# Softmax division of the 64-wide heads moved from the values to the probabilities, two head pairs per value job

### What does this kernel compute?

```python
# L1 cross attention, H=16 heads of 64
q = (x @ Wq).reshape(B, 256, 16, 64); k = (ctx @ Wk)...; v = (ctx @ Wv)...
attn = softmax(einsum('bhid,bhjd->bhij', q, k) * 64 ** -0.5)
x = x + einsum('bhij,bhjd->bhid', attn, v).reshape(B, 256, 1024) @ Wo + bo
# L1 FFN, E=8 experts of 64, top 2 of the sigmoid gates
h = gelu(einsum('bsd,edh->bseh', x, W1) + b1)
y = einsum('bseh,ehd->bsed', h, W2) + b2
x = x + einsum('bse,bsed->bsd', gate_full, y) + gelu(x @ Ws1 + bs1) @ Ws2 + bs2
```

### What was edited?

The probabilities of each 64-wide pair are now divided before they are turned: head a of the pair by GpSimd (`da`, one instruction over 128x512), head b by VectorE (`db`, two of 128x256). Their transposes wait for the division instead of for the exponentials. The spreading of the inverses on GpSimd, their transposes on TensorE, their copy on ScalarE and the multiplication on VectorE go. One `vo` job holds the values of two pairs (a whole bank) and ScalarE copies it out, 32 jobs instead of 64. The job `wb1` goes: the turned gate weights are written into eight spare rows of `fT`'s last chunk and `b2` into the same rows of the shared expert's weights, so that the shared product adds the bias; it waits for `w1T`, and its Gelu writes 64 rows instead of 128. All tables are new.

```diff
-                def r1_part(p, n):      # GpSimd
-                    pool.wait_ge(inv_ready, plan.inverses["r1", p, n])
...
-                    nc.gpsimd.tensor_copy(inv_wide[:, p % 2].rearrange("p t (a e) -> p t a e", a=2),
-                                          inv[:, slot_of("P", p, n)].rearrange("p a t -> p t a").unsqueeze(3).broadcast_to([P, T, 2, HD1])).then_inc(inv_wide_ready, 1)
+                def da_part(p, n):
+                    g = slot_of("P", p, n)
                     pool.wait_ge(inv_ready, plan.inverses["r1", p, n])
+                    nc.gpsimd.tensor_tensor(probs[:, g, 0], probs[:, g, 0], inv[:, g, 0].unsqueeze(2).broadcast_to([P, T, S]), ALU.mult).then_inc(divided[0], 1)
...
-                def i1_part(p, n):      # ScalarE
-                    of = arrived("vo", p, n)
...
-                    nc.scalar.activation(invT[:, p % 2, :], of[:, S:2 * S], ACT.Copy).then_inc(invT_ready, 1)
+                def vo_part(c, n):
+                    of = arrived("vo", c, n)
+                    if c == 0 and n >= 1:
+                        act.wait_ge(*was_filled("o1", 0, n - 1))
+                    copy_out(o1T[:, 2 * c:2 * c + 2, :], of.rearrange("p (c s) -> p c s", c=2))
...
-                        ins = nc.scalar.activation(fT[:, c, :], of[:, (c % 2) * S:(c % 2 + 1) * S], ACT.Gelu, bias=b1_1[:, c:c + 1], scale=1.0)
+                        rows = P if c < CF else F1
+                        ins = nc.scalar.activation(fT[0:rows, c, :], of[0:rows, (c % 2) * S:(c % 2 + 1) * S], ACT.Gelu, bias=b1_1[0:rows, c:c + 1], scale=1.0)
...
+                def db_part(p, n):      # VectorE
+                    g = slot_of("P", p, n)
+                    dve.wait_ge(inv_ready, plan.inverses["r1", p, n])
+                    for t in range(T):
+                        ins = nc.vector.tensor_scalar(probs[:, g, 1, t, :], probs[:, g, 1, t, :], inv[:, g, 1, t:t + 1], None, ALU.mult)
+                    ins.then_inc(divided[1], 1)
...
-                def vo_part(p, n):
-                    of = arrived("vo", p, n)
...
-                    dve.wait_ge(invT_ready, plan.closed["i1", p, n])
-                    read(nc.vector.tensor_tensor(o1T[:, p, :], of[:, 0:S], invT[:, p % 2, :], ALU.mult))
...
                 def ta_part(p, n):      # TensorE
-                    pe.wait_ge(probs_ready, plan.exps["e1", 2 * p, n])
+                    pe.wait_ge(divided[0], plan.divided["da", p, n])
                     turn_probs(("ta", p, n), probs[:, slot_of("P", p, n), 0])
                 def tb_part(p, n):
-                    pe.wait_ge(probs_ready, plan.exps["e1", 2 * p + 1, n])
+                    pe.wait_ge(divided[1], plan.divided["db", p, n])
...
-                def vo_part(p, n):
-                    pe.wait_ge(inv_wide_ready, plan.wide["r1", p, n])
-                    to = open_job("vo", p, n)
-                    for t in range(T):
-                        nc.tensor.transpose(to[:, S + t * P:S + (t + 1) * P], inv_wide[:, p % 2, t], ident[:])
+                def vo_part(c, n):
+                    to = open_job("vo", c, n)
                     for name in ("ta", "tb"):
-                        pe.wait_ge(*was_read(name, p, n))
-                    for k in range(T):
-                        for a in range(2):
-                            h = 2 * p + a
-                            ins = nc.tensor.matmul(to[a * HD1:(a + 1) * HD1, 0:S], v1[:, k, h * HD1:(h + 1) * HD1], turned_tile(("e1", h, n))[:, k, :],
-                                                   start=k == 0, stop=k == T - 1)
+                        pe.wait_ge(*was_read(name, 2 * c + 1, n))
+                    for half in range(2):
+                        for k in range(T):
+                            for a in range(2):
+                                h = 4 * c + 2 * half + a
+                                ins = nc.tensor.matmul(to[a * HD1:(a + 1) * HD1, half * S:(half + 1) * S], v1[:, k, h * HD1:(h + 1) * HD1],
+                                                       turned_tile(("e1", h, n))[:, k, :], start=k == 0, stop=k == T - 1)
...
                 def shared_part(_, n):
                     pe.wait_ge(*was_read("f", CF // 2, n))
+                    pe.wait_ge(*was_read("w1T", 0, n))
                     token_major(("shared", 0, n), D, [(fT[:, CF, :], w2_1[:, E, :])])
```

More of the change, by code:

```diff
@@ L64 @@
            "xaT": SOFT, "q1": SOFT, "o1": ELEM, "xfT": SOFT, "gate1": SOFT, "f": SOFT, "g": ELEM,
-           "w1T": ELEM, "wb1": ELEM, "shared": ELEM}
+           "w1T": ELEM, "shared": ELEM}
 FIRST_TURN = 2
@@ L102 @@
-    "pool": """
[L103 to L107, removed]
+        ctxT:0:0 warm:30:0 ctxnT:0:0 v0x:0:0 xT:0:0 k0x:0:0 q0x:0:0 sx:0:0 ctxnT:0:1 warm:26:1 tx:0:0 xT:0:1 vx:0:0 o0x:0:0 k1:0:0 k0x:0:1 warm:24:2
@@ new lines @@
+        srcT:0:0 q0:0:0 k0:0:0 q0x:0:1 q_scores:0:0 v0:0:0 k1:1:0 ctxT:0:1 v0x:0:1 mt:0:0 k_scores:0:0 k1:2:0 q_scores:1:0 v0o:0:0 k1:3:0 mt:1:0
+        k_scores:1:0 v1:0:0 q_scores:2:0 v0o:1:0 ot:0:0 v1:3:0 mt:2:0 k_scores:2:0 q_scores:3:0 v0o:2:0 ot:1:0 mt:3:0 k_scores:3:0 ot:2:0 sx:0:1
+        v1:2:0 v0o:3:0 ot:3:0 tx:0:1 o0nT:0:0 vx:0:1 o0:0:0 v1:1:0 o0x:0:1 warm:28:3 srcT:0:1 x1T:0:0 q0:0:1 k0:0:1 gate0:0:0 v0:0:1 q_scores:0:1
+        h:0:0 h:1:0 h:2:0 mt:0:1 k_scores:0:1 h:3:0 q_scores:1:1 v0o:0:1 w0T:0:0 y:0:0 mt:1:1 h:4:0 k_scores:1:1 wb0:0:0 y:1:0 y:2:0 y:3:0
@@ new lines @@
+        q_scores:2:1 y:4:0 h:6:0 h:7:0 h:5:0 y:6:0 ot:0:1 mt:2:1 v0o:1:1 k_scores:2:1 y:7:0 y:5:0 q_scores:3:1 v0o:2:1 ot:2:1 ot:1:1 warm:6:4 mt:3:1
+        warm:8:5 k_scores:3:1 ctxT:0:2 ctxnT:0:2 xaT:0:0 xT:0:2 q1:0:0 v0o:3:1 s1:0:0 ot:3:1 s1:1:0 o0nT:0:1 q1:1:0 q1:2:0 o0:0:1 k0x:0:2 v0x:0:2
+        s1:2:0 q0x:0:2 q1:3:0 tb:0:0 ta:0:0 s1:3:0 ta:1:0 x1T:0:1 tb:1:0 gate0:0:1 h:0:1 sx:0:2 tb:2:0 h:2:1 h:1:1 ta:2:0 vo:0:0 s1:4:0 tb:3:0 ta:3:0
+        s1:5:0 vo:1:0 w0T:0:1 tx:0:2 y:0:1 h:4:1 y:1:1 wb0:0:1 s1:6:0 y:4:1 tb:4:0 ta:4:0 h:5:1 s1:7:0 ta:5:0 vx:0:2 y:2:1 h:6:1 tb:5:0 h:3:1 o0x:0:2
@@ new lines @@
+        ta:6:0 vo:2:0 tb:6:0 y:6:1 y:3:1 h:7:1 srcT:0:2 ta:7:0 y:5:1 q0:0:2 tb:7:0 k0:0:2 y:7:1 v0:0:2""",
+    SOFT: """
+        ctxT:0:0 v0x:0:0 k0x:0:0 ex:0:0 tx:0:0 srcT:0:0 k0x:0:1 k1:0:0 k0:0:0 v0:0:0 k1:1:0 ctxT:0:1 v0x:0:1 e0:0:0 e0:1:0 e0:2:0 e0:3:0 k1:2:0
+        v0o:0:0 k1:3:0 e0:4:0 e0:5:0 e0:6:0 e0:7:0 v1:0:0 v0o:1:0 e0:8:0 e0:9:0 e0:10:0 e0:11:0 v1:3:0 v0o:2:0 e0:12:0 e0:13:0 e0:14:0 e0:15:0 ex:0:1
+        v0o:3:0 v1:2:0 tx:0:1 o0nT:0:0 v1:1:0 srcT:0:1 x1T:0:0 k0:0:1 h:0:0 v0:0:1 h:1:0 pick0:0:0 e0:0:1 e0:1:1 e0:2:1 e0:3:1 h:2:0 h:3:0 v0o:0:1
+        e0:4:1 e0:5:1 h:4:0 e0:6:1 e0:7:1 h:6:0 h:7:0 h:5:0 v0o:1:1 e0:8:1 e0:9:1 e0:10:1 e0:11:1 v0o:2:1 e0:12:1 ctxT:0:2 e0:13:1 xaT:0:0 e0:14:1
+        e0:15:1 q1:0:0 v0o:3:1 o0nT:0:1 e1:0:0 q1:1:0 e1:1:0 q1:2:0 e1:2:0 k0x:0:2 e1:3:0 v0x:0:2 q1:3:0 e1:4:0 ta:0:0 ta:1:0 x1T:0:1 e1:5:0 e1:6:0
+        e1:7:0 h:0:1 pick0:0:1 h:2:1 h:1:1 ex:0:2 vo:0:0 ta:2:0 ta:3:0 e1:8:0 e1:9:0 vo:1:0 e1:10:0 tx:0:2 e1:11:0 h:4:1 ta:4:0 h:5:1 e1:12:0 e1:13:0
+        ta:5:0 h:6:1 h:3:1 e1:14:0 e1:15:0 ta:6:0 vo:2:0 h:7:1 srcT:0:2 ta:7:0 k0:0:2 v0:0:2""",
@@ new lines @@
+    ELEM: """
+        moments_ctx:0:0 moments_x:0:0 normal_x:0:0 moments_m1:0:0 normal_ctx:0:0 moments_x:0:1 ctxnT:0:0 normal_m1:0:0 xT:0:0 normal_x:0:1 q0x:0:0
+        moments_ctx:0:1 mx:0:0 normal_ctx:0:1 moments_m1:0:1 dx:0:0 normal_m1:0:1 ctxnT:0:1 xT:0:1 vx:0:0 o0x:0:0 moments_src:0:0 normal_src:0:0
+        q0:0:0 q0x:0:1 m0:0:0 m0:1:0 m0:2:0 m0:3:0 mt:0:0 m0:4:0 m0:5:0 m0:6:0 m0:7:0 mt:1:0 m0:8:0 m0:9:0 m0:10:0 m0:11:0 mt:2:0 ot:0:0 m0:12:0
+        m0:13:0 m0:14:0 m0:15:0 mt:3:0 ot:1:0 ot:2:0 mx:0:1 moments_ctx:0:2 dx:0:1 ot:3:0 vx:0:1 o0:0:0 moments_ln1:0:0 o0x:0:1 moments_src:0:1
+        finish_ln1:0:0 normal_src:0:1 q0:0:1 gate0:0:0 m0:0:1 m0:1:1 m0:2:1 m0:3:1 moments_x:0:2 mt:0:1 pick0:0:0 m0:4:1 m0:5:1 m0:6:1 m0:7:1 mt:1:1
+        normal_x:0:2 w0T:0:0 y:0:0 wb0:0:0 moments_m1:0:2 y:1:0 normal_m1:0:2 y:2:0 normal_ctx:0:2 y:3:0 m0:8:1 m0:9:1 y:4:0 m0:10:1 m0:11:1 mt:2:1
+        y:6:0 ot:0:1 y:7:0 y:5:0 m0:12:1 m0:13:1 m0:14:1 m0:15:1 moments_ln2:0:0 mt:3:1 finish_ln2:0:0 moments_xa:0:0 ot:1:1 ot:2:1 normal_xa:0:0
+        ctxnT:0:2 xT:0:2 ot:3:1 m1:0:0 m1:1:0 m1:2:0 m1:3:0 o0:0:1 moments_ln1:0:1 r1:0:0 db:0:0 finish_ln1:0:1 r1:1:0 q0x:0:2 m1:4:0 tb:0:0 m1:5:0
+        db:1:0 m1:6:0 m1:7:0 tb:1:0 r1:2:0 db:2:0 gate0:0:1 tb:2:0 mx:0:2 pick0:0:1 r1:3:0 db:3:0 tb:3:0 m1:8:0 m1:9:0 dx:0:2 m1:10:0 w0T:0:1 m1:11:0
+        y:0:1 y:1:1 wb0:0:1 r1:4:0 db:4:0 r1:5:0 db:5:0 y:4:1 tb:4:0 m1:12:0 m1:13:0 m1:14:0 m1:15:0 vx:0:2 y:2:1 r1:6:0 db:6:0 tb:5:0 o0x:0:2
+        moments_src:0:2 normal_src:0:2 r1:7:0 tb:6:0 y:6:1 db:7:0 y:3:1 y:5:1 q0:0:2 tb:7:0 y:7:1 moments_ln2:0:1""",
@@ new lines @@
+    "pool": """
+        moments_x:0:0 moments_ctx:0:0 moments_m1:0:0 moments_x:0:1 xb:0:0 moments_ctx:0:1 moments_m1:0:1 moments_src:0:0 x1b:0:0 masked_q:0:0 xb:0:1
```

(88 more changed lines are left out.)

112 lines of the change are left out of this document (22 added, 90 removed).

### What did one profiled run look like?

How to read it: one execution, slowest core, us unless ns; L and a number is a source line. 1 busy time by engine, 2 the same in 40 slices (tenths; PEclk the granted TensorE clock), 3 DMA queues, 4 the chain that set the end, 5 groups by cost and what they waited for, 6 DMA issues and landing times.

```text
span 773.5 us, 16351 instructions
## 1 busy us (share of the span) xinstructions
PE 736.3 (95%) x5788; PEld 543.4 (70%) x5788; DVE 509.0 (66%) x1620; ACT 453.5 (59%) x1250; POOL 147.9 (19%) x284
## 2 busy tenths in 40 slices
...
DMA packets 18287, 9.50 MB, mean 12 GB/s; under 512 B 8656, under 2 KB 17376, under 8 KB 18208
## 3 DMA queue, kind: packets, MB, share of 16 engines
...
## 4 chain that ended last, share of the span: by engine, by line
PE 80%; DVE 11%; ACT 5%; issue 2%; POOL 1%; ACTq 1%; DMA 1%; DVEq 0%; POOLq 0%
PE ring L1044 16%; PE scores L1070 8%; PE ring L1116 8%; PE ring L1230 8%; PE ring L1052 8%; PE ring L1142 8%; DVE maxima L801 5%; PE scores L1093 5%; PE scores L1108 4%; PE ring L1031 3%; PE ring L1161 3%; PE ring L1210 2%; PE ring L1136 2%; DVE acc L974 2%; ACT probsT L621 1%
## 5 line engine op out<-in xcount | busy, mean ns | idle before, releaser
L606 ACT ACTIVATE probs<-scores,neg_max 128x256 f32<-128x256 f32 x272 | 126.4, 479 | 22.3 <-DVE neg_max L791 15.8
L801 DVE TENSOR_REDUCE maxima<-scores 128x2 f32<-128x512 f32 x128 | 79.6, 683 | 45.7 <-PE scores L1093 45.0
L791 DVE TENSOR_REDUCE neg_max<-scores 128x2 f32<-128x512 f32 x136 | 91.2, 678 | 20.1 <-PE scores L1070 18.8
L621 ACT ACTIVATE probsT<-scores 128x512 f32<-128x512 f32 x128 | 67.2, 604 | 44.7 <-PE scores L1108 44.6
L1116 PE MATMUL ring<-ident,probs 128*128 128x128 f32 x544 | 79.4, 276 | 0.2 <-DVE acc L974 0.2
L1116 PEld LDWEIGHTS ring<-ident,probs 128*128 128x128 f32 x544 | 62.5, 141 | 16.8 <-issue 9.9
L673 ACT ACTIVATE hT<-ring,b 128x256 f32<-128x256 f32 x128 | 53.7, 475 | 33.5 <-PE ring L1044 33.4
L570 POOL COPY inv_wide<-inv 128x256 f32<-128x256 f32 x64 | 25.7, 402 | 247.6 <-DVE inv L826 218.4
L1070 PE MATMUL scores<-k1T,q 64*128 64x256 f32 x512 | 69.4, 397 | 2.5 <-ACT probsT L621 2.3
L1142 PE MATMUL ring<-probsT,v 128*64 128x256 f32 x512 | 69.4, 392 | 0.0
L1230 PE MATMUL ring<-w,hT 128*128 128x128 f32 x512 | 67.1, 280 | 0.0
...
## 6 DMA issues: line engine op xcount, KB each, us to landing
...
```

The lines of the kernel that those rows point to most:

```text
L606: ins = nc.scalar.activation(probs[:, g, a, t, :], score_bank[plan.banks[exp]][:, t, :], ACT.Exp, bias=neg_max[:, g, a, t:t + 1], scale=1. ...
L621: nc.scalar.activation(turned_tile(("e0", h, n)), score_bank[h % PER][:], ACT.Exp, scale=1.0).then_inc(probs_ready, 1)
L791: nc.vector.tensor_reduce(neg_max[:, g, a, :], score_bank[plan.banks[exp]][:], axis=AXIS_X, op=ALU.max, negate=True).then_inc(max_ready, 1)
L801: nc.vector.tensor_reduce(maxima[:, r, :, at], score_bank[j][:], axis=AXIS_X, op=ALU.max, negate=True).then_inc(max_ready, 1)
```

### What were the times without the change?

| | |
|---|---|
| Median of 3 runs | 775.54 us (774.23 to 779.61) |
| Profiled execution | 775.33 us, its span 773.5 us |
| TensorE clock granted, mean | 0.987 |
| TensorE busy | 736.3 us, 95% |
| VectorE busy | 509.0 us, 66% |
| ScalarE busy | 453.5 us, 59% |
| GpSimd busy | 147.9 us, 19% |
| Chain that ended last | TensorE 80%, VectorE 11%, ScalarE 5%, issue 2%, GpSimd 1% |

### Did it help?

Faster: a run takes 0.5% less time than it did.

| | before | after |
|---|---|---|
| Median, 18 runs each | 774.29 us (771.08 to 779.61) | 770.83 us (768.63 to 778.68) |
| Ratio after / before | | 0.995, 95% interval 0.9927 to 0.9974 |
| Profiled execution, its span | 775.33 us, 773.5 us | 773.09 us, 771.0 us |
| TensorE busy / idle | 736.3 / 37.2 us | 712.3 / 58.7 us |
| VectorE busy | 509.0 us | 547.9 us |

The account below looks back on a forecast made before the run. The prediction took TensorE to bound the kernel, busy 89.36 of 90 us in the stretch from 320 to 410 us. From 775.5 us it took off 22 and added 3 for waits: about 756 us, range 749 to 768.

Parts of the forecast that it names:

- What leaves TensorE: On TensorE, the bounding engine: removed inverse transposes 14.1 us, value-job changeovers 4.5 and bias job 3.6, together 22 us saved.
- The other two terms: On TensorE: two inverse transposes at each of 64 pairs, 14.1 us, and the last FFN's bias job, 3.6 us.
- GpSimd's price: 64 divisions of 128x512 on GpSimd, estimated 1.45 us each: 93 us on top of 148, at most 31% busy.
- VectorE's added work: VectorE gives up 64 x 421 ns and takes 128 x 350 ns: plus 18 us, staying near 70% busy.
- The strongest rival: GpSimd's division, sharing memory with VectorE, takes say 3 us; TensorE waits 0.4 us or more per pair: about 782 us.
- I charge 3 us: At the start and in the last sequences' drain, TensorE waits for the division between exponentials and transposes: 3 us added.
- An average of 70% busy on VectorE: VectorE over the whole kernel: with 18 us added in 775 it stays near 70%, so it does not become the bound.

### Why was the prediction wrong?

The forecast was 756 us (749 to 768), 2.5% faster; the kernel took 770.8 against 774.3, 0.5% faster. The direction held, the size did not.

- **What leaves TensorE: right.** 22 us were summed from the removed transposes of the inverses (14.1), half the changeovers into value jobs (4.5) and the bias job (3.6). TensorE's busy time fell by 24.0 us, 3.1 in each steady turn (the work from one sequence's output projection to the next one's), and a value job of two pairs takes 1.88 us where two took 2.02. The other two terms were not measured one by one.
- **GpSimd's price: wrong, harmless in itself.** Its division of 128x512 was scaled to 1.45 us from an add of 128x256; it takes 1.04.
- **VectorE's added work: a term that was mis-sized, and it cost time.** Plus 18 us was forecast, from the removed multiplications and 128 divisions at 350 ns. VectorE's busy time grew by 38.9. The divisions took 501 ns in the mean, 20 us more than at 345 (0.156 x 128), and two groups outside the change grew by another 9 us (two normalizations in the 8-wide layer, `src` from 410 to 721 ns and `x1f` from 368 to 640, 16 of each). They stand still while GpSimd's division runs; a fourth of what `src` grew by comes from the new order, which puts it beside a GpSimd addition (490 ns with the old work in the new order). The Trainium skill's "GPSIMD Engine Reference", section "Key points", says that GpSimd shares its SBUF interfaces with VectorE, with contention for instructions in a 2-port mode or with two SBUF inputs. The trace agrees: `x1f` (two SBUF inputs) was lengthened, instructions that read PSUM were not, nor were two statistics instructions with one SBUF input under a GpSimd addition. VectorE's divisions and `src` have one tensor input and were lengthened too, which would be the 2-port case; no trace shows the mode that an instruction ran in.
- **The strongest rival: right place, wrong victim.** It said that VectorE's SBUF work would slow GpSimd's division to some 3 us. GpSimd's division never took more than 1.062 us; VectorE's took up to 1.234.
- **"I charge 3 us" for waits: this is the step that failed, and where the 15 us went.** TensorE's idle time rose by 21.5 us. The waits were looked for at the start and in the drain, and behind the divisions. At the start TensorE idles 2.7 us less than before; the five turns, which were charged nothing, gained 18.3 us of idle time, and the end 6.0. An average of 70% busy on VectorE (it came to 71%) was taken as proof that VectorE would not hold TensorE up. It does, in a few places of each turn.

The main cause of the small gain is that GpSimd's division runs at the same time as VectorE's SBUF instructions and holds them up. With that division cut to two columns the kernel took 762.15 us, ratio to before 0.981 instead of 0.995: 10.7 us, 1.4 us a turn. With it kept whole on a tile that nobody reads, so that no transpose waited for it, the kernel took 772.47 us, no less than with the change whole (770.83), so its latency is not the cost.

The second cause is the new order. With both divisions cut the kernel took 758.15 us, still with 2.4 us of idle time a turn against 0.6 before; with all the old work put in the new order the turn grew from 87.7 to 90.8 us and the kernel from 778.56 to 791.93, with the same waits for VectorE where one turn meets the next. TensorE's idle time in a steady turn is 0.6 us before, 3.9 after, 2.7 with GpSimd's division cut and 2.4 with both cut. Of the 3.3 us of new idle time 1.2 then go with the contention (1.4 in the length of the turn, as TensorE's busy time falls a little too), 0.3 with VectorE's own division, and 1.8 stay with the order. Inside a steady turn the order thus idles TensorE longer than the contention does; for the whole kernel only the contention has a price that was measured alone, 10.7 us, as the new order differs at the start and in the drain too. What the change would gain in an order as tight as the old one stays open: it wasn't tried, as the old tables don't fit jobs that wait for a division.

The start pays nevertheless: the first output projection of the 64-wide attention comes 5.5 us earlier than before, about half of it from less work on TensorE and half from less idle time, at nearly the same granted clock (0.96, before 0.95). The next four turns lose 1.5 us of it again, and the rest of the run, where the last sequences drain, another 1.5.
